# Attention stacks filled by 8 strided DMAs of 32 rows per batch instead of 16 DMAs of 16 neighbouring rows

### What does this kernel compute?

```python
def _L1_xattn_ref(q, k, v, Wq, Wk, Wv, Wo):
    ...
    scale = Dm ** (-0.5)
    qh = (q @ Wq.T).reshape(Bq, Nq, Hh, Dh).transpose(0, 2, 1, 3)
    kh = (k @ Wk.T).reshape(Bq, Lk, Hh, Dh).transpose(0, 2, 1, 3)
    vh = (v @ Wv.T).reshape(Bq, Lk, Hh, Dh).transpose(0, 2, 1, 3)
    attn = jnp.einsum('bhnc,bhlc->bhnl', qh * scale, kh)
    attn = jax.nn.softmax(attn, axis=2)
    attn = attn / jnp.sum(attn, axis=-1, keepdims=True)
    out = jnp.einsum('bhnl,bhlc->bhnc', attn, vh)
    out = out.transpose(0, 2, 1, 3).reshape(Bq, Nq, Dm)
    return out @ Wo.T
...
    x = x + jnp.tanh(g_xattn[0]) * _L0_xattn_ref(_layernorm(x, axis=-1), ctx_1024, ctx_1024, ...)
    x = x + jnp.tanh(g_ffn[0]) * _L0_ffn_ref(_layernorm(x, axis=-1), ...)
    x = x + jnp.tanh(g_xattn[1]) * _L1_xattn_ref(_layernorm(x, axis=-1), ctx_1024, ctx_1024, ...)
    x = x + jnp.tanh(g_ffn[1]) * _L1_ffn_ref(_layernorm(x, axis=-1), ...)
```

### What does the change do?

The rows of a stack are ordered otherwise: the four copies of one dimension lie in neighbouring rows (row 4r + i is copy i), where each copy had 16 rows of its own. The two heads of a pair keep their halves of 64 rows. So copy i of both halves is one DMA from 128 partitions into the 32 rows i, i+4, i+8, and so on. The scores' matmuls read the same rows as before, and the counts that are waited for are halved.

```diff
             def stack(name, a, par):
 
                 sp.wait_ge(taken[name], a + 1)
                 if not isinstance(a, int) or a >= 2:
                     sp.wait_ge(scores_done, (a - 1) * H)
-                for u in range(2):
-                    for i in range(COPIES):
-                        r0, part = u * (COPIES * C) + i * C, part_of[name][i]
-                        src = parts[name][u * (P // 2):(u + 1) * (P // 2), part * KD:(part + 1) * KD, :]
-                        sp.dma_start(stacked[name][par][r0:r0 + C, :, :].bitcast(f32), src)\
-                            .then_inc(stack_in[name][par], 16)
+                for i in range(COPIES):
+                    part = part_of[name][i]
+                    dst = stacked[name][par][i:P:COPIES, :, :].bitcast(f32)
+                    sp.dma_start(dst, parts[name][:, part * KD:(part + 1) * KD, :]).then_inc(stack_in[name][par], 16)
...
-                    act.wait_ge(stack_in[name][1 - par], filled(n - 1, 1 - par, 16 * 2 * COPIES))
+                    act.wait_ge(stack_in[name][1 - par], filled(n - 1, 1 - par, 16 * COPIES))
...
-                        pe.wait_ge(stack_in[name][par], filled(n, par, 16 * 2 * COPIES))
+                        pe.wait_ge(stack_in[name][par], filled(n, par, 16 * COPIES))
```

### What did one profiled run look like?

How to read it: one execution, slowest core, us unless ns; L and a number is a source line. 1 busy time by engine, 2 the same in 40 slices (tenths; PEclk the granted TensorE clock), 3 DMA queues, 4 the chain that set the end, 5 groups by cost and what they waited for, 6 DMA issues and landing times. The chain is left out here.

```text
span 1663.4 us, 36023 instructions
## 1 busy us (share of the span) xinstructions
PE 1421.3 (85%) x9141; PEld 1176.2 (71%) x9142; DVE 844.3 (51%) x2484; ACT 757.2 (46%) x2268; POOL 472.7 (28%) x736
## 2 busy tenths in 40 slices
PE   7997789279999999974789889788828999996998
PEld 5774566279999999963556556555517999995887
DVE  3766587434343444322768788777733223221344
ACT  2221233144444444421878788778713444442322
POOL 1012277401111111113134435343231222212454
PEclk9998798689999999995989999999868999998999
DMA  3119011211111111107869787787432222221443
GB/s 102 52 61 335 7 70 63 98 58 45 50 44 50 44 50 45 50 30 158 125 122 176 149 177 147 156 150 151 86 101 86 69 71 71 69 73 63 129 135 116
DMA packets 108836, 159.42 MB, mean 96 GB/s; under 512 B 16458, under 2 KB 73012, under 8 KB 108532
## 3 DMA queue, kind: packets, MB, share of 16 engines
q1 hardware_dynamic: 84748, 100.20, 25.5%
q0 software_dynamic: 19104, 52.19, 11.3%
q10 hardware_dynamic: 4936, 6.48, 1.2%
HBM read 79.38 MB, written 45.88 MB: 75 GB/s over the span
## 5 line engine op out<-in xcount | busy, mean ns | idle before, releaser
L1124 PE MATMUL e_up_ps<-sb_e_xt,sb_v_spec 128*128 128x128 f32 x3408 | 406.6, 276 | 1.2 <-DVE sb_v_spec L1005 1.2
L1124 PEld LDWEIGHTS e_up_ps<-sb_e_xt,sb_v_spec 128*128 128x128 f32 x3408 | 394.7, 193 | 1.7 <-ACT sb_e_xt L1042 1.6
L1027 POOL DMA_DIRECT2D expert_rows<-sb_e_out x142 | 108.9, 767 | 603.3 <-DVE sb_e_out L1091 603.3
L1135 PE MATMUL e_out_ps<-sb_ffn,sb_e_h 128*128 x1136 | 268.9, 380 | 1.7 <-DVE sb_e_out L1091 1.7
L1135 PEld LDWEIGHTS e_out_ps<-sb_ffn,sb_e_h 128*128 128x128 f32 x1136 | 205.0, 190 | 24.4 <-issue 2.5
L1449 DVE TENSOR_REDUCE sb_d_neg_max<-d_s_ps 128x2 f32<-128x512 f32 x256 | 166.8, 682 | 79.0 <-PE d_s_ps L1524 76.5
L1338 ACT ACTIVATE sb_v_spec<-d_s_ps,sb_d_neg_max 128x256 f32<-128x256 f32 x384 | 181.4, 505 | 34.1 <-DVE sb_d_neg_max L1449 33.9
L1091 DVE TENSOR_TENSOR sb_e_out<-e_out_ps,sb_down_bias 128x256 f32<-128x256 f32 x142 | 60.3, 425 | 192.4 <-PE e_out_ps L1135 192.4
L1042 ACT COPY sb_e_xt<-e_xt_ps 128x256 f32<-128x256 f32 x142 | 52.9, 373 | 223.9 <-PE e_xt_ps L1110 223.9
L1080 DVE SCALAR_TENSOR_TENSOR sb_e_h<-e_up_ps,sb_e_up_cols,sb_e_act_out 128x128 f32<-128x128 f32 x284 | 80.0, 345 | 144.5 <-PE e_up_ps L1124 144.5
L1524 PE MATMUL d_s_ps<-sb_d_q_stack,sb_d_k_stack 64*128 64x256 f32 x512 | 99.4, 342 | 60.3 <-DMA sb_d_q_stack<-sb_ffn 55.9
(11 more groups left out here) (246 smaller groups left out, 2129.0 us busy)
## 6 DMA issues: line engine op xcount, KB each, us to landing
sb_e_xg<-routed_rows SPq DMA_DIRECT2D x142, 128.0 KB, 2.0
expert_rows<-sb_e_out POOLq DMA_DIRECT2D x142, 128.0 KB, 2.1
sb_d_k_stack<-sb_ffn SPq DMA_DIRECT2D x128, 128.0 KB, 5.5
sb_d_q_stack<-sb_ffn SPq DMA_DIRECT2D x128, 128.0 KB, 8.0
sb_ffn<-L_ffn_W SPq DMA_DIRECT2D x24, 512.0 KB, 10.1
sb_ffn<-L_ffn_ew SPq DMA_DIRECT2D x16, 512.0 KB, 9.2
sb_ctx_in<-ctx SPq DMA_DIRECT2D x16, 256.0 KB, 2.8
sb_x<-x SPq DMA_DIRECT2D x16, 256.0 KB, 2.9
```

The source lines that it names most:

```text
L1027: pool.dma_start(g.expert_out[layer][ds((s - 2) * P, P), :], out[p][:])\
L1124: k = nc.tensor.matmul(up_ps[u][q][:, f * P:(f + 1) * P], up_w[q][:, at:at + P], xt[q][:, c, :], start=c == 0, stop=c == KD - 1)
L1135: k = nc.tensor.matmul(out_ps[:, 0:D], h[p][:, f, :], w[:, ds(e, 1), at:at + D], start=f == 0, stop=f == KF - 1)
```

### How fast was the old version?

| | |
|---|---|
| time, median of 3 runs | 1670.84 us (1666.67 to 1671.08) |
| the profiled execution | 1665.02 us, span 1663.4 us |
| TensorE busy in the span | 1421.3 us (85%) |
| VectorE, ScalarE, GpSimd busy | 844.3, 757.2, 472.7 us |
| attention of the second layer, 760 to 1215 us | TensorE 370.67, VectorE 323.61, ScalarE 343.58 us busy; DMA engines 0.74 |

### What was predicted before the run?

The prediction took attention's q stack wait, 55.9 us, as the largest loss, with transfers lagging issues. At least 38 us could go by issues, all with faster transfers, some returning: 36 us off 1670.84 gives 1635 us, range 1606 to 1667.

### What happened to the run time?

New time over old: 0.9664, so faster.

The changed kernel takes 1615.58 us (1614.87 to 1616.11, 4 runs) against 1670.96 us (1666.67 to 1678.07) of the kernel before in the same comparison: ratio 0.9664, 95% interval 0.9631 to 0.9698, or 55.4 us less. The span of its profiled execution is 1614.5 us, 48.9 us less than before.

What follows compares the result with a forecast made beforehand.

Steps and rivals of the forecast that it cites:

- the wait for the q stack before each batch's scores: In attention, TensorE's wait before each batch's first score matmul: 55.9 us in 16 waits, the largest thing to win.
- transfers lag behind issues: In one attention batch the last q issue ended at 932.74 us, the waiting matmul started at 942.80: transfers lag 10 us.
- 16 engines slowing each other on neighbouring rows: Stack DMAs: engines writing 16 neighbouring rows slow each other, 32 spread rows less; a few us a batch could remove all 55.9.
- The estimate's other half: Stack DMAs: reading the source from all 128 partitions also lets engines slow each other less; no separate size given.
- the price of the issues: Stack DMA issues: 8 of about 0.60 us go per batch, four for q, so its last is issued about 2.4 us earlier.
- engines at their limit: Stack transfers: if bytes alone limit the DMA engines, earlier issues only lengthen the queue; near 1668 us, 0.12 within 0.3%.
- the issue term: q stack wait in attention: earlier issues remove at least 16 x 2.4 = 38 us of the 55.9.
- the next waits: In attention, ScalarE's exponentials and the weighing come forward as waits and return some of the gain; no separate size given.

### Why the forecast of a faster kernel held, and the gain was larger than forecast

**The main cause.** Each stack DMA wrote neighbouring SBUF rows, and such transfers were slow; the change spreads the rows that one DMA writes. With the 16 DMAs, their 64 source partitions, bytes and packets kept, and only the destination changed from 16 neighbouring rows to every fourth row, the kernel took 1618.56 us against 1676.85 us on the same chip: the whole gain of the change (ratio 0.9644, 0.959 to 0.9698, against 0.9664, 0.9631 to 0.9698). In that run TensorE's wait for the q stack fell from 55.9 to 6.4 us. With neighbouring rows kept and the 16 DMAs merged to 8 (each head's scores then mix the two heads of its pair, with the same amount of work), the kernel took 1675.14 us (ratio 0.999, 0.9966 to 1.0013) and the wait stayed at 54.4 us.

**Right: the place.** The forecast put the loss on the wait for the q stack before each batch's scores, 55.9 us in 16 waits. It went to 4.5 us in one wait.

**Right: transfers lag behind issues, and rows matter.** In one batch before, the last q issue had ended 10 us before the matmul that waited, and the DMA engines moved 180 GB/s when nearly always busy. Their busy share in 40 slices, in tenths, from 951 to 962 us before, and from 941 to 953 us after, where they moved 248 GB/s:

```profile
DMA  1058489999998899999967999999999999999989
```

```profile
DMA  0000049846699999899885409979999998998685
```

The forecast read this, as an estimate, as 16 engines slowing each other on neighbouring rows. That the rows decide is shown: the median of a 2,048-byte packet was 184 ns with 16 neighbours, 85 ns when the same 16 DMAs wrote every fourth row, and 84 ns with the change. That the engines hold each other up fits the packets, as some of them took 84 ns with neighbours too, so a write into such a row is not slow by itself; no run shows it outright. The estimate's other half, a source read from all 128 partitions, was not needed: the kernel that kept reading from 64 took 1618.56 us. The Trainium skill, page "SBUF — State Buffer", section "Door 1: The DMA port swizzle", says that a DMA's bandwidth follows the number of SBUF ports that its partitions reach, 4 ports for 16 neighbouring rows. Every second and every fourth row come close to each other, as its map has it, in which rows 32 apart share a port: 1617.91 and 1618.56 us, and 120 and 112 ns for the mean packet against 179 with neighbours. The run with 32 neighbours does not follow it (see "Open").

**Wrong: the price of the issues.** The step "at least 16 x 2.4 = 38 us of the 55.9 could go by the issues" failed. With 8 issues in place of 16 and neighbouring rows the kernel gained nothing measurable (1675.14 against 1676.85 us): the last q issue of a batch came earlier, and its scores waited longer behind it, 12.3 us where it was 10.1. The forecast had named this very mechanism, engines at their limit, but as what would leave the time unchanged, and still let the issue term carry the sum. The gain that it reached through the issues came from the transfers, so that 1635 us lies near the measured 1615.58 is in part luck.

**Wrong in size: what returns.** The forecast took 36 us of the 55.9, holding back some 20 us because the next waits would come forward. The measured gain was 55.4 us, so hardly any came back. In the attention TensorE's idle time ahead of the scores was 60.3 us before and 10.1 us after, 50.2 us less, and no new wait took its place: the largest that remain are of 5 to 7 us. These lines of the groups view of the attention (busy, mean ns, then idle time before them and its releasers), for the scores and for ScalarE's exponentials, are of before and of after:

```profile
L1524 PE MATMUL d_s_ps<-sb_d_q_stack,sb_d_k_stack 64*128 64x256 f32 x512 | 99.4, 342 | 60.3 <-DMA sb_d_q_stack<-sb_ffn 55.9 <-ACT sb_v_spec L1338 4.0
L1338 ACT ACTIVATE sb_v_spec<-d_s_ps,sb_d_neg_max 128x256 f32<-128x256 f32 x384 | 181.4, 505 | 34.1 <-DVE sb_d_neg_max L1449 33.9
```

```profile
L1522 PE MATMUL d_s_ps<-sb_d_q_stack,sb_d_k_stack 64*128 64x256 f32 x512 | 98.4, 337 | 10.1 <-ACT sb_v_spec L1336 5.5 <-DMA sb_d_q_stack<-sb_ffn 4.5
L1336 ACT ACTIVATE sb_v_spec<-d_s_ps,sb_d_neg_max 128x256 f32<-128x256 f32 x384 | 182.8, 518 | 2.6 <-DVE sb_d_neg_max L1447 2.6
```

ScalarE's exponentials, which the forecast feared as the next limit, had idled behind the same wait by way of VectorE's maxima of the scores (34.1 us) and closed up with it (2.6 us). Here the pipeline had stalled as a whole and gave the stall back as a whole, until another engine was nearly full: TensorE, busy for 23.02 of 24.00 us.

**The sum by the trace.** The first score starts at 777.1 us in place of 785.3 (8.2 us earlier), from the first to the last score it is 367.5 us in place of 413.3 (45.8 us less), and from there to the end 469.9 us in place of 464.8 (5.1 us more): together 48.9 us, the difference of the spans. Of the 8.2 us, 2.3 lie ahead of the first issue of a k stack (764.9 in place of 767.2 us), where the change does nothing yet. The 5.9 that are left and the 45.8 make 51.7 us, and the wait for the q stack shrank by 51.4. The 5.1 us more go with the granted clock of TensorE. These windows from the last score to the end are of before and of after (us, busy time of TensorE, its weight loads, VectorE, ScalarE and GpSimd, then the clock as a share of full speed, DMA share, GB/s):

```profile
1198.00:1664.00 466.00, 404.43 (x2530) 365.09 (x2528) 151.91 (x336) 153.58 (x463) 134.50 (x177) 0.93 0.28 88
```

```profile
1144.00:1615.00 471.00, 408.93 (x2530) 369.22 (x2528) 151.46 (x335) 153.57 (x463) 134.74 (x177) 0.92 0.27 87
```

The same 2,530 instructions kept TensorE busy 4.5 us longer. Eight projection matmuls in the tail of the attention took 3.78 us at a granted clock of 0.50, the lower level of 1.2 GHz, where the same eight took 1.99 us at 1.00 before. No run tested what moved the clock there. The rest of the 55.4 us between the medians is the spread of the runs: the kernel before was profiled in an execution of 1665.02 us, faster than any of the four that were compared.

**Open.** Why 32 neighbours in one DMA are as slow as 16. Every second of 32 rows took 1617.91 us, and all of 32 rows, half as many DMAs, 1675.14. By the port map of the same page and section of the Trainium skill both reach 8 ports, so here the measurement decides: the ports that a whole transfer reaches do not set the time. The two runs agree if the DMA deals its rows to the engines one at a time, so that the 16 engines first write the first 16 neighbours and then the next 16. The packets' 95th percentile, 328 and 301 ns, about four times 84, would fit four engines at one port, and 173 and 184 ns two; the 131 ns of the changed kernel fits less well. That is an inference: no run here shows which engine wrote which row, and none wrote rows that by this map all share one port.

### What carries over to other kernels?

When many small DMAs lag behind their issues and the DMA engines are busy at half the rate that they reach elsewhere in the same trace, look at the rows that one DMA writes, ahead of the number of DMAs. Lay copies out so that the rows written by one DMA lie apart; a step of two was enough here, and the matmul that reads the tile does not care about the order of rows as long as both operands share it. Merging DMAs gained nothing here, where the transfers and not the issues ended last; price the issues only after the trace has shown which of the two the engine waits for. Once the wait is gone, faster transfers no longer show in the time, so compare layouts by their packets too.

### What did the runs show of the hardware that was not expected?

Twice as many rows in one DMA did not help while they were neighbours (10.1 us from issue to landing for 256 KB into 32 neighbours, 8.0 us for 128 KB into 16), and for the kernel's time a step of two did all that a step of four did. Transfers behind the slow ones on the same queue were held up too: the 512 KB expert weights landed in 9.2 us before and in 5.4 us with the change, and with the 16 DMAs kept and every fourth row written in 4.4 us.
